# Row statistics on VectorE between the products of probabilities, and weight units rounded there in the output projection's PSUM banks

**Trace summary.** One profiled execution on the slowest core, in us unless ns is written; L12 is line 12 of the kernel. 1 busy time (PEld: TensorE's weight loads), 2 busy tenths in 40 slices (PEclk: granted clock), 3 DMA queues, 4 the chain that ended last, 5 costly groups with the idle time before them and its releaser, 6 DMA issues.

```text
span 1170.5 us, 16715 instructions
## 1 busy us (share of the span) xinstructions
PE 1059.8 (91%) x5533; PEld 494.0 (42%) x5533; DVE 938.6 (80%) x1955; ACT 465.3 (40%) x770; POOL 566.5 (48%) x571
## 2 busy tenths in 40 slices
PE   5455988989889878899999999999999999999997
PEld 3131434434334233344444444444444444444443
DVE  3688869779797573799998888998888989989863
ACT  2334665665665534233333333333333333333321
POOL 4213758577575553353544435435444354354442
PEclk8777999999999978999999999999999999999998
DMA  6663557565675654133332333334323333333251
GB/s 217 223 218 92 118 146 166 152 173 132 177 177 134 172 149 123 64 86 88 94 87 72 82 87 84 71 87 94 76 81 85 87 78 76 87 88 76 73 92 43
DMA packets 227788, 131.91 MB, mean 113 GB/s; under 512 B 178841, under 2 KB 193953, under 8 KB 227489
## 3 DMA queue, kind: packets, MB, share of 16 engines
q1 hardware_dynamic: 226880, 130.33, 43.4%
q10 hardware_dynamic: 864, 1.05, 0.2%
HBM read 57.68 MB, written 19.66 MB: 66 GB/s over the span
## 4 chain that ended last, share of the span: by engine, by line
PE 72%; DVE 18%; issue 3%; DMA 2%; ACT 2%; POOL 1%; SPq 0%; ACTq 0%; DVEq 0%; POOLq 0%
PE bank L1474 38%; PE bank L1491 19%; DVE nm L941 5%; PE bank L632 4%; PE bank L580 3%; PE bank L658 3%; PE bank L662 2%; PE bank L644 2%; DVE w_maxima L1007 2%; DVE st L906 1%; DVE probs_out L946 1%; DVE xr L951 1%; DVE rd L936 1%; DMA xc<-in_x_dram 1%; DVE w_unit L998 1%
## 5 line engine op out<-in xcount | busy, mean ns | idle before, releaser
L1474 PE MATMUL bank<-gate_up,qf 128*128 128x512 f16 (+1 forms) x2304 | 466.1, 364 | 8.2 <-DMA qf<-xhl 4.1
L1474 PEld LDWEIGHTS bank<-gate_up,qf 128*128 128x128 f16 x2304 | 226.5, 98 | 246.3 <-issue 10.1
L1491 PE MATMUL bank<-down_w,h_across 128*128 128x512 f16 x1056 | 235.9, 382 | 4.8 <-DMA h_across<-h_parts 4.8
L1424 POOL TENSOR_TENSOR h<-h,hsn 128x512 f32<-128x512 f32 (+1 forms) x96 | 93.3, 986 | 153.7 <-DVE hsn L1621 153.7
L1491 PEld LDWEIGHTS bank<-down_w,h_across 128*128 128x128 f16 x1056 | 103.9, 98 | 128.5 <-issue 9.0
L1539 ACT ACTIVATE bank<-h 128x512 f32<-128x512 f32 (+1 forms) x96 | 54.3, 566 | 236.2 <-DVE h L1595 236.2
L1432 POOL TENSOR_TENSOR h_parts<-h,h_parts 128x512 f16<-128x512 f32 (+1 forms) x96 | 102.0, 1075 | 0.0
L1576 DVE TENSOR_TENSOR h<-sg,bank 128x512 f32<-128x512 f32 (+1 forms) x96 | 61.1, 637 | 44.7 <-ACT sg L1522 44.7
L1530 ACT CAST h_parts<-h 128x512 f16<-128x512 f32 (+1 forms) x96 | 55.9, 583 | 102.7 <-POOL h L1424 102.7
L632 PE MATMUL bank<-woh,ohl 128*128 128x512 f16 x256 | 82.5, 383 | 12.5 <-DVE xr L951 10.0
L1266 POOL TENSOR_TENSOR xc<-xc,xs 128x512 f32<-128x512 f32 x32 | 33.9, 1060 | 114.1 <-DVE xc L1261 114.1
(11 more groups left out here) (173 smaller groups left out, 1642.6 us busy)
## 6 DMA issues: line engine op xcount, KB each, us to landing
xc<-in_x_dram SPq DMA_DIRECT2D x8, 1024.0 KB, 5.5
qs<-qh SPq DMA_DIRECT2D x64, 128.0 KB
xr<-in_x_dram SPq DMA_DIRECT2D x8, 1024.0 KB, 5.5
x_after_attention<-xr SPq DMA_DIRECT2D x32, 256.0 KB, 3.1
xc<-x_after_attention SPq DMA_DIRECT2D x32, 256.0 KB, 2.9
yr<-x_after_attention SPq DMA_DIRECT2D x32, 256.0 KB, 3.0
out_dram<-yr SPq DMA_DIRECT2D x32, 256.0 KB, 2.0
qs<-ql SPq DMA_DIRECT2D x32, 128.0 KB
```

The costliest lines, as they stand in the source:

```text
L1424: g.tensor_tensor(blocks(hb[p][:, a:b]), blocks(hb[p][:, a:b]), per_block(hsn[:, a // BLK:b // BLK], WIDE[c] // BLK), ALU.mult).then_inc(s ...
L1474: m = mm(bank[GU_BANKS[c][half]][:, 0:WIDE[c]], xt[:, a, :], w[:, kt, col:col + WIDE[c]], start=n == 0, stop=n == 3 * KT - 1)
L1491: m = mm(bank[7][:], across(ft, h), w[:, ft, :], start=ft == 0 and n == 0, stop=ft == FT - 1 and n == 2)
```

**Timings so far.**

- time, median of 3 runs: 1172.96 us (1172.73 to 1173.11)
- profiled execution, its own time: 1172.33 us
- its span: 1170.5 us
- busy PE / DVE / ACT / POOL: 1059.8 / 938.6 / 465.3 / 566.5 us
- chain that ended last: PE 72%, DVE 18%, issue 3%, DMA 2%, ACT 2%, POOL 1%
- chunk 4 to 5, 315.40 to 363.80 us: span, busy PE / DVE / ACT / POOL: 48.40, 42.97 / 38.20 / 28.95 / 31.43 us
- the same stretch, granted TensorE clock: 0.96

**Reference program.**

```python
def fp4_quant_dequant(x):            # blocks of 16 along the last dimension
    xb = x.reshape(shape[:-1] + (shape[-1] // 16, 16))
    scale = jnp.maximum(jnp.max(jnp.abs(xb), axis=-1, keepdims=True) / 6.0, 1e-12)
    idx = jnp.searchsorted(_MID, jnp.abs(xb / scale))
    return (_GRID[idx] * jnp.sign(xb / scale) * scale).reshape(shape)

def attention(q, k, v):              # 16 heads of 32; q: 2 x 2048 x 512, k and v: 2 x 128 x 256
    qh, kh, vh = heads(q @ Wq + bq), heads(k @ Wk + bk), heads(v @ Wv + bv)
    attn = softmax(einsum('bhqd,bhkd->bhqk', qh, kh) / sqrt(32))
    return merge(einsum('bhqk,bhkd->bhqd', attn, vh)) @ Wo + bo

def ffn(x):
    gate, y = fp4_linear(x, w_gate), fp4_linear(x, w_up)      # 512 -> 1408
    return fp4_linear(silu(gate) * y, w_down)                 # 1408 -> 512

x = x + tanh(g_xattn[0]) * attention(layernorm(x), ctx, ctx)
x = x + tanh(g_ffn[0]) * ffn(layernorm(x))
```

**Patch.** The layernorm statistics of chunk i + 2 move on VectorE from around the row maxima to behind the first (moments) and second (aggregation, now with `bn_aggr`) copy of the products of probabilities. GpSimd's rstd and shift move behind the scaling back of all units, and the normalisation moves from ScalarE to the end of VectorE's part of the chunk. The magnitudes of the weight units are taken between the exponentials, in banks 0 and 1, which the output projection uses; VectorE rounds the units between the copies of the products; and TensorE's waits follow the banks.

```diff
@@ -122,7 +122,7 @@
-        lt = sb("lt", [P, 5, TC], f32, ph)
+        lt = sb("lt", [P, TC, 2], f32, ph)
...
@@ -487,14 +487,12 @@
                         g.partition_all_reduce(w_all, w_max, P, ABSMAX).then_inc(s["wall_ok"], 1)
                     if i < last:
                         pool.wait_ge(s["wn_ok"], i + 1)
-                        for w in here[0:3]:
-                            unit_scaled(w)
-                        if i + 2 <= last:
-                            norm_stats(i + 2)
-                        for w in here[3:]:
+                        for w in here:
                             unit_scaled(w)
                         for w in here:
                             unit_back(w)
+                        if i + 2 <= last:
+                            norm_stats(i + 2)
                     else:
                         tiles.scaled(pool, 0, 0)
                         tiles.rstd(pool, 0, 1)
...
@@ -566,10 +564,8 @@
                         if r == 0:
                             if mt >= 2:
                                 pe.wait_ge(s["qf_ok"], KT * i + mt - 1)
-                            elif i == 2 and mt == 0:
-                                pe.wait_ge(s["wq_q"], len(units[0]))
-                            elif i >= 3 and mt == 0:
-                                pe.wait_ge(s["x1_ok"], TC * (i - 2))
+                            elif i >= 2 and mt == 0:
+                                pe.wait_ge(s["wq_q"], units[i - 2][-1].u + 1)
                         if mt == 0:
                             if term == 0:
                                 pe.wait_ge(s["xt_hi"], KT * i + kt + 1)
...
@@ -651,7 +647,7 @@
                     elif i == last:
                         pe.wait_ge(tiles.s["xq_ok"], 1)
                     elif i >= 1:
-                        pe.wait_ge(s["wq_q"], units[i][-1].u + 1)
+                        pe.wait_ge(s["on_ok"], HG * i)
                     for g in range(G):
                         h = hg * G + g
                         pe.wait_ge(s["exp_ok"], H * i + h + 1)
...
@@ -799,9 +795,9 @@
                     if w.slot >= 2:
                         act.wait_ge(s["wq_q"], w.u - 1)
                     elif i >= 1:
-                        act.wait_ge(s["on_ok"], HG * i)
+                        act.wait_ge(s["x1_ok"], TC * i)
                     act.wait_ge(s["wq_a"], w.u + 1)
-                    b = bank[(6 if i >= 1 else 0) + w.slot % 2]
+                    b = bank[w.slot % 2]
                     a.activation(b[:, 0:w.width], raw[w.slot][:, 0:w.width], ACT.Abs, scale=GRID
                                  ).then_inc(s["wq_m"], 1)
 
...
@@ -841,18 +837,11 @@
                     if i >= 1:
                         act.wait_ge(s["nm_dma"], 32 * i)
                     a.activation(nh[:], bank[2][0:H, :], ACT.Copy, scale=1.0 / MAXROW).then_inc(s["nh_ok"], 1)
-                    if 1 <= i < last:
-                        for w in here[0:3]:
-                            unit_magnitude(i, w)
-                        if i + 2 <= last:
-                            normalise(i + 2)
-                        for w in here[3:]:
-                            unit_magnitude(i, w)
-                    elif i == last:
+                    if i == last:
                         act.wait_ge(s["on_ok"], HG * i)
                         tiles.magnitude(act, 0, 0, 0, 6)
                         tiles.centred(act, 0, 1, 1)
-                    else:
+                    elif i == 0:
                         act.wait_ge(s["wred"], 3)
                     for n in range(H):
                         act.wait_ge(s["s_ps"], H * i + n + 1)
...
@@ -864,8 +853,9 @@
                         if i == 0 and n == 7:
                             for w in here:
                                 unit_magnitude(i, w)
-                        if i == 0 and n == 11:
-                            normalise(i + 2)
+                        if i >= 1 and n in (3, 7, 11):
+                            for w in (here[0:2], here[2:3], here[3:])[n // 4]:
+                                unit_magnitude(i, w)
                         if i == last and n == 7:
                             for w in range(3):
                                 act.wait_ge(w_tr[w], 16 * max(crossings(e) for e in every if e.part == w))
...
@@ -903,30 +893,29 @@
                 def moments(i):
                     dve.wait_ge(x_in, 16 * (i + 1))
                     for t in range(TC):
-                        c = d.bn_stats(st[:, t, :], xc[:, t, :])
-                    c.then_inc(s["st_ok"], 1)
+                        d.bn_stats(st[:, t, :], xc[:, t, :]).then_inc(s["st_ok"], 1)
 
                 def stats(i):
-                    dve.wait_ge(s["st_ok"], i + 1)
-                    d.tensor_tensor(lt[:, 0, :], st[:, :, 1], st[:, :, 4], ALU.add)
-                    d.tensor_tensor(lt[:, 1, :], st[:, :, 1], st[:, :, 4], ALU.subtract)
-                    d.tensor_tensor(lt[:, 2, :], st[:, :, 2], st[:, :, 5], ALU.add).then_inc(s["ln_a"], 1)
-                    dve.wait_ge(s["ln_a"], i + 1)
-                    d.tensor_tensor(lt[:, 3, :], lt[:, 1, :], lt[:, 1, :], ALU.mult)
+                    for t in range(TC):
+                        dve.wait_ge(s["st_ok"], TC * i + t + 1)
+                        d.bn_aggr(lt[:, t, :], st[:, t, :]).then_inc(s["ln_a"], 1)
+                    dve.wait_ge(s["ln_a"], TC * (i + 1))
                     if i >= 1:
                         dve.wait_ge(s["shift_ok"], i)
-                    d.tensor_scalar(negmean[:], lt[:, 0, :], -0.5, None, ALU.mult).then_inc(s["ln_b"], 1)
-                    dve.wait_ge(s["ln_b"], i + 1)
-                    d.tensor_scalar(lt[:, 4, :], lt[:, 3, :], 0.25, EPS, ALU.mult, ALU.add).then_inc(s["ln_c"], 1)
-                    dve.wait_ge(s["ln_c"], i + 1)
-                    d.scalar_tensor_tensor(ve[:], lt[:, 2, :], 1.0 / D, lt[:, 4, :], ALU.mult, ALU.add
-                                           ).then_inc(s["ve_ok"], 1)
+                    d.tensor_scalar(negmean[:], lt[:, :, 0], -1.0, None, ALU.mult)
+                    d.tensor_scalar(ve[:], lt[:, :, 1], 1.0, EPS, ALU.mult, ALU.add).then_inc(s["ve_ok"], 1)
 
                 def x_low(i):
                     for kt in range(KT):
                         dve.wait_ge(s["xt_hi"], KT * i + kt + 1)
                         d.tensor_tensor(xtl[:, kt, :], bank[2 + kt][:], xth[:, kt, :], ALU.subtract
                                         ).then_inc(s["xt_lo"], 1)
+
+                def normalise(i):
+                    dve.wait_ge(s["shift_ok"], i + 1)
+                    for t in range(TC):
+                        d.tensor_scalar(xc[:, t, :], xc[:, t, :], rstd[:, t:t + 1], shift[:, t:t + 1],
+                                        ALU.mult, ALU.add).then_inc(s["xn_ok"], 1)
 
                 def sums(i, half):
 
...
@@ -991,7 +980,7 @@
 
                 def unit_rounded(i, w):
 
-                    r, m = raw[w.slot][:, 0:w.width], bank[(6 if i >= 1 else 0) + w.slot % 2][:, 0:w.width]
+                    r, m = raw[w.slot][:, 0:w.width], bank[w.slot % 2][:, 0:w.width]
                     dve.wait_ge(s["wq_m"], w.u + 1)
                     d.scalar_tensor_tensor(r, m, GRID_MIN, r, ALU.max, ALU.add).then_inc(s["wq_t"], 1)
                     dve.wait_ge(s["wq_t"], w.u + 1)
...
@@ -1033,33 +1022,33 @@
                             tiles.scales(dve, 0, 0)
                         if i == last and n == 7:
                             tiles.stats(dve, 0, 1)
-                    if 1 <= i and i + 2 <= last:
-                        moments(i + 2)
                     dve.wait_ge(s["nh_ok"], i + 1)
                     d.scalar_tensor_tensor(nl[:], bank[2][0:H, :], 1.0 / MAXROW, nh[:], ALU.mult, ALU.subtract
                                            ).then_inc(s["nl_ok"], 1)
                     if i == 0:
                         block_maxima(2)
-                        moments(i + 2)
-                        stats(i + 2)
                         weight_powers()
                         unit_scales(i)
-                    elif i + 2 <= last:
-                        stats(i + 2)
                     if i == last:
                         tiles.rounded(dve, 0, 0, 6)
                     if i >= 1:
                         for t in range(TC):
                             x_out(i - 1, t)
-                            for w in here[t:t + 1]:
-                                unit_rounded(i, w)
-                        for w in here[TC:]:
-                            unit_rounded(i, w)
                     for hg in range(HG):
                         o_raw(i, hg)
+                        if i + 2 <= last:
+                            if hg == 0:
+                                moments(i + 2)
+                            if hg == 1:
+                                stats(i + 2)
                         if i == 0 and hg == 1:
                             for w in here:
                                 unit_rounded(i, w)
```

(7 more changed lines are left out.)

**Forecast.** Prediction: a chain of engines taking turns sets the end of a middle attention chunk. Chunks 1 to 5 add 48 us, chunk 6 about 6, chunk 0 about 3: 57 us, so 1230 us likeliest, between 1206 and 1252.

**Effect.** The edit cost 8.3% of the run time.

The changed kernel takes 1270.94 us (median of 4 runs, 1267.57 to 1273.36) against 1173.03 us before: ratio 1.0832, 95% interval 1.0806 to 1.0857, that is 98 us more. It is slower, as forecast, but above the range.

A forecast was written before the change was run, and what follows sets the result against it.

The forecast's parts named there:

- The ring of engines: Second half of a chunk: exponentials queue behind magnitudes, which wait for VectorE's roundings behind product copies; 2.8 us a group becomes over 5.
- the normalisation on VectorE: After the last copy of a middle chunk, VectorE's normalisation takes about 2 us, an estimate.
- the gains at the head of the chunk: Before the products of probabilities: 1.5 us from statistics leaving the stretch before the projection, 3.2 us from no bank wait.
- the turns of the ring: Product, copy 0.7, rounding 1.3, magnitude 0.6, exponentials 2.4 in sequence: over 5 us a group, 7 with the statistics.
- chunk 6: Attention chunk with the exponentials held up by magnitudes and roundings, but without the statistics: about 6 us slower.
- The forecast's next residuals at 374.3: Middle chunk, counted from 346.8: the next query split's residuals start at 374.3 instead of 363.8, 10.5 us later.
- its tail of 9.6 us: After the last copy: two roundings 2.6, last scaling back 1.0, rstd and shift 1.2, normalisation about 2, unit scales 2.8.
- The rest of the tail: After the last copy, besides normalisation: two roundings 2.6 us, last scaling back 1.0, rstd and shift 1.2, unit scales 2.8.
- The unit scales: Last operation after a middle chunk's last copy, before the next residuals: 2.8 us; it stood there before the change too.
- Chunk 0: First attention chunk, which gets the normalisation at its end: about 3 us slower.
- the forecast's 10.5 us less 1.5: Middle chunk: next residuals 10.5 us later, less 1.5 us gained before the projection; 9 to 10 us a chunk, 48 for five.

**Why the forecast had the direction and missed the size.**

The forecast was 1230 us, with a range of 1206 to 1252; measured were 1271 us, so 57 us were forecast and 98 us came. The ring of engines was foreseen and is there. What failed is the pricing of the sum: the normalisation on VectorE was put at 2 us and took 5.67, the gains at the head of the chunk were put at 4.7 us and came to 2.5, the turns of the ring were 2.4 us short, and chunk 6 was put at half of its cost. In the last three, TensorE's slower restart after its stops has a part, and it was put at nothing.

**The main cause is the ring of engines that the rounding forms with the exponentials.** ScalarE takes its work in order. The magnitude of weight unit 2 stands ahead of exponentials 8 to 11, that of unit 4 ahead of 12 to 15; each needs a rounding of VectorE, VectorE does it behind the copy of the previous product, that copy needs the product, and the product its exponentials. The time from one copy to the next went from 2.8 and 1.9 us to 7.8 and 6.7 us. With the magnitudes placed behind the exponentials, and nothing else changed, the kernel took 1215.7 us instead of 1270.9: 55 of the 98 us. The rounding's part of the change alone made it 82 us slower, the statistics' part alone 16 us.

**Two gains at the head of the chunk, 1.5 and 3.2 us.** Said to come from the statistics leaving the stretch before the output projection, and from the products no longer waiting for the rounding. The first half of a middle chunk became only 2.5 us shorter (32.1 us against 34.6). In chunk 6, which has no statistics, it became 0.2 us shorter (32.5 against 32.7). The traces divide it. From the first row maximum to the last projection product a middle chunk took 25.2 us against 27.0: the statistics' gain, 1.9 us, came. The gap from there to the first product of probabilities shrank from 3.2 us to 0.8 only, because the products of queries with keys lie in it too; before, the wait for the rounding itself was only 1.1 us of the 3.2:

```profile
350.02 1.55 PE L658 MATMUL bank<-probs_out,v 128*32 128x512 f32 x8 [1.06 <-DVE w_unit L998]
```

And 1.7 us, in chunk 6 2.2 us, were lost at the start: the first row maximum came 6.1 us behind the residuals of the query split (6.6 in chunk 6) where it was 4.4. After TensorE's stop the transposes ended later, and the first query products ran at the lower clock, 16 in 4.6 us against 15 in 3.4 us. The forecast had nothing for that.

**The turns of the ring, 7 us and over 5 us.** Right in kind, and 7.8 and 6.7 us in the trace. The forecast's next residuals at 374.3, less its tail of 9.6 us, put the end of the last copy 17.9 us behind the first product; it came 20.3 us behind it, against 11.0 before: 2.4 us more than forecast. The four steps with a price (copy 0.7, rounding 1.3, magnitude 0.6, exponentials 2.4) add up to 5.0 us, and the product between the last exponential and the copy had next to none. In the last turn it took 1.7 us. About 1.1 of them are its price at the full clock, as before and as in the kernel where only GpSimd waits, where the turn took 6.1 us at a granted clock of 1.00; the other 0.6 us came with a granted clock of 0.64. In the second half as a whole the clock was 0.74, where the kernel before had 0.88 in one middle chunk and 1.00 in the one ahead of it, and TensorE stood still 3.1, 2.6 and 6.6 us at a time. The stop was costed, the slower restart behind it was not.

**The normalisation on VectorE, "about 2, an estimate".** This is the largest single miss, 3.7 us a middle chunk and 18 us in all. Four tiles took 5.67 us, because GpSimd added the bias to the residual rows at the same time. With GpSimd made to wait, they took 1.91 us, and the kernel 1243.7 us, 27 us less. The Trainium skill, page "SBUF — State Buffer", section "Who interferes with whom", says that a VectorE `tensor_scalar` in a two-port mode and a GpSimd instruction contend for one pair of ports and that whoever comes second is blocked. The trace agrees that they contend: 1480 ns beside GpSimd, 540 ns alone. The estimate took an idle neighbour for granted. It should have asked what GpSimd does at that moment, and GpSimd had been made free to start exactly then, since rstd and shift are its last work of a chunk.

**The rest of the tail.** Two roundings (2.6 us) came as forecast, and scaling back, rstd and shift nearly (2.4 us, 2.2 forecast). The unit scales took 1.5 us, and 2.8 were counted. With rstd and shift put ahead of the scaling back, in a kernel whose magnitudes already stood behind the exponentials and whose GpSimd already waited, the time fell from 1197.4 to 1188.5 us, so that wait was on the path.

**Chunks 0 and 6.** Chunk 0 cost 2.5 us (3 forecast). Chunk 6 cost 12.8 us where 6 were forecast: the ring cost 10.7 us there and the last roundings 2.3, and of the gain of 3.2 us that was to be set against them 0.2 were left.

Together: the forecast's 10.5 us less 1.5 are 9.0 us for a middle chunk (so 45 us for five, where 48 stood in the sum). To these come 2.2 us from the head, 2.4 from the ring, 3.7 from the normalisation and 0.2 from the wait ahead of it, less 1.3 from the unit scales: 16.2 us, as measured. All five are 85 us, chunk 6 is 13, chunk 0 and the remainder under 4. The spans of the two profiled executions differ by 101 us.

**What stays open.** With all three edits (magnitudes behind the exponentials, GpSimd's bias addition behind the normalisation, rstd and shift ahead of the scaling back) the kernel still took 1188.5 us against 1171.3. The trace shows what is left of the tail there, VectorE's last roundings, a normalisation of 2.6 us and transposes at the lower clock behind them, but no run took these apart. What the clock alone cost was not isolated either; the run that made only GpSimd wait gained 8 us beyond the normalisation, and that part was not there again once the magnitudes stood behind the exponentials.

**What to carry to other kernels.**

Before side work goes into an in-order queue between steps of the main path, follow what it waits for: if that comes back to the output of the same path, each pass turns from overlap into a sum of latencies, even where every engine has time to spare. Side work that needs the last result belongs behind the exponentials or products that the next result needs, and not ahead of them. When an elementwise SBUF operation moves to VectorE, look at what GpSimd does at that time; and when TensorE gets stops of several microseconds, count its next products at the lower clock.

**What the runs showed of the hardware.**

- VectorE's `tensor_scalar` with two per-row operands, 128x512 in f32 and SBUF to SBUF, took 540 ns with GpSimd idle and 1480 ns beside a GpSimd `tensor_tensor`, which slowed as well: four took 5.47 us instead of 4.95 us.
- That was already visible inside one group of the changed kernel. In chunk 0 GpSimd finished while VectorE was halfway, and four normalisations took 3.32 us instead of 5.67:

```profile
119.80 5.15 POOL L434 TENSOR_TENSOR xr<-xr,bo_b 128x512 f32<-128x512 f32 x4
...
122.83 3.32 DVE L917 TENSOR_SCALAR xc<-xc,rstd,shift 128x512 f32<-128x512 f32 x4
```

- Four `bn_aggr` of 128x6 took 0.37 us together, 0.6 us with the two small operations behind them, where seven small operations on 128x4 had taken 3.4 us. Much of that is again GpSimd's presence: it was scaling units beside the seven, and three of them took 0.9 to 1.1 us each. In chunk 0 of the kernel before, with GpSimd idle, all seven took 1.0 us.
- After a stop of 6.6 us for the normalisation, and three single transposes about 1 us apart, 13 transposes took 3.03 us, with a granted clock of 0.50. Before, all 16 took 1.97 us right behind the products, at 1.00:

```profile
361.08 1.97 PE L557 MATMUL bank<-ident,xc 128*128 128x128 f32 x16
```

  The Trainium skill, page "TensorE: Matmul & The Clock Gate", section "What's actually happening", gives 1.2 GHz for an idle array and 2.4 GHz for a busy one; by that rule, the trace agrees, with about half the pace after the stop.
